# A graph-attention block whose prologue is rebuilt: first batch read at once, weights split in place, first keys stacked by halves

## The diff under test

The prologue is rewritten.
- All of the first batch's x is loaded by four transfers into the probability buffer and stays there. Statistics and normalisation read it there, without a second load.
- The weights are turned and split into the buffers in which they are used (`w_proj`, `w_v`, `w_out`) or, for later groups, into buffers that are not yet in use (`k_stack[:, 1]`, `o_in`, the second half of `q_stack`). The first group needs no reload. The stores to DRAM move from the prologue to the first 14 units, and so do the reloads for the second group.
- The normalised x is turned into `hT` by ScalarE (high part) and VectorE (low part), through four banks; GpSimd no longer splits it.
- The first group's keys are stacked half by half, each half as soon as it is in DRAM; only the first half of the queries is stacked before unit 0. The second half is stored at unit 2 and stacked from unit 9.
- The first two of four value pieces run ahead of the units. The second group's pieces start at unit 7 in place of 8.

The diff, cut to its core:

```diff
-    pieces = pieces_of(0, V, run(0, 2, 2, 2, 2)) + pieces_of(1, KQZ, run(8, 2, 3, 3, 1, 2, 1))
+    pieces = pieces_of(0, V[2:], run(0, 2, 2)) + pieces_of(1, KQZ, run(7, 2, 3, 3, 1, 3, 1))
...
-K_ROWS_AT = ((18, 18, 18, 22), (6, 10, 14, 18), (6, 10, 14, 18), (14, 18, 18, 22))
+K_ROWS_AT = ((18, 18, 22, 22), (6, 10, 14, 18), (6, 10, 14, 18), (14, 18, 18, 22))
...
+W_K, W_Q, W_V, W_O = range(4)
+FIRST = ((W_K, 0), (W_K, 1), (W_K, 2), (W_K, 3), (W_Q, 0), (W_Q, 1), (W_Q, 2), (W_Q, 3),
+         ("ln", 0), ("ln", 1), ("ln", 2), ("ln", 3), ("ln", 4), ("ln", 5), ("ln", 6), ("ln", 7), ("piece", 0), ("piece", 1),
+         (W_V, 0), (W_V, 1), (W_V, 2), (W_V, 3), ("piece", 2), ("piece", 3), ("piece", 4), ("piece", 5),
+         (W_O, 0), (W_O, 1), (W_O, 2), (W_O, 3), ("piece", 6))
+TURNED = tuple(what for what in FIRST if what[0] != "piece")
+STORES_AT = {2: ((W_K, 1), (W_K, 0), (W_Q, 1)), 3: ((W_Q, 0),), 8: ((W_K, 2), (W_Q, 2)), 12: ((W_K, 3), (W_Q, 3))}
+RELOADS_AT = {4: W_K, 5: W_Q}
+V_STORES_AT, V_RELOAD_AT, Q_STACK_AT = {7: 1, 13: 0}, 17, 9
...
+        v_stage = q_stack[:, :, HALF:N]
         w_raw = probT[:].rearrange("p h c n -> p (h c n)").rearrange("p (w o d) -> p w o d", w=4, o=DC)
+
+        x0 = prob[:].rearrange("p d n -> p (d n)").rearrange("p (t d) -> p t d", t=NT)
+
+        def qk_home(which, g):
+
+            if g == 0:
+                return w_proj[:, which].rearrange("p s c e -> p (s c e)")
+            if g == 3:
+                return o_in[:, which].rearrange("p s c e -> p (s c e)")
+            return k_stack[:, 1, 2 * (g - 1) + which, :]
+
+        def first_home(kind, i):
+
+            if kind == "ln":
+                return [hT[part][:, :, i * P:(i + 1) * P] for part in (HI, LO)]
+            if kind == W_O:
+                return [w_out[:, part, i, :] for part in (HI, LO)]
+            if kind == W_V:
+                half, pair = divmod(i, 2)
+                if half == 0:
+                    return [w_v[:, part, 2 * pair:2 * pair + 2, :].rearrange("p c e -> p (c e)") for part in (HI, LO)]
+                return [v_stage[:, 2 * part + pair, :] for part in (HI, LO)]
+            return [qk_home(kind, i)[:, part * DC * P:(part + 1) * DC * P] for part in (HI, LO)]
+
+        def bank_of(n):
+            return ps[:, 4 + n % 4, :] if n < len(BEFORE) else side_bank
...
-            def store_split_weights(i):
-                sp.wait_ge(s_whi, DC * (i + 1))
-                sp.wait_ge(s_wlo, DC * (i + 1))
-                if i < len(QK_WEIGHTS):
-                    for g in range(G):
-                        sp.dma_start(w_split[i, g].rearrange("p (s e) -> p s e", e=P),
-                                     w_stage[i][:, :, g * P:(g + 1) * P].bitcast(F32)).then_inc(s_wst, 16)
-                else:
-                    for half in range(VH):
-                        sp.dma_start(wv_split[half].rearrange("p (s e) -> p s e", e=VW),
-                                     w_stage[i][:, :, half * VW:(half + 1) * VW].bitcast(F32)).then_inc(s_wst, 16)
+            def store_qk_weights(which, g):
+
+                sp.wait_ge(s_flo, turned_until(which, g))
+                sp.dma_start(w_split[which, g], qk_home(which, g).bitcast(F32)
+                             ).then_inc(s_wst[which] if g < 2 else s_wst_late, 16)
+
+            def store_v_weights(half):
+                sp.wait_ge(s_flo, turned_until(W_V, 2 * half + 1))
+                kept = w_v[:].rearrange("p s c e -> p (s c e)") if half == 0 else v_stage
+                to = wv_split[half] if half == 0 else wv_split[half].rearrange("p (a e) -> p a e", e=HALF)
+                sp.dma_start(to, kept.bitcast(F32)).then_inc(s_wst_v[half], 16)
...
+            def stack_first_k(half, r):
+
+                cols = slice(half * HALF, (half + 1) * HALF)
+                sp.wait_ge(s_kdr, 16 * (half + 1))
+                sp.dma_start(k_stack[r * HD:(r + 1) * HD, 0, :, cols].bitcast(F32),
+                             k_split[:, r % 2, cols].rearrange("(h d) n -> d h n", d=HD)).then_inc(s_k0, 16)
...
+                if g == 1:
+                    sp.wait_ge(s_wst_late, 16 * 4)
...
-            load_x(0, 0)
-            load_x(0, 1)
+            for j in range(NT // 2):
+                sp.dma_start(x0[:, 2 * j:2 * j + 2, :],
+                             x[0, 2 * j * P:2 * (j + 1) * P, :].rearrange("(t p) d -> p t d", p=P)).then_inc(s_x0[j], 16)
             for i, w in enumerate(w_dram):
                 sp.dma_start(w_raw[:, i], w.rearrange("(o p) d -> p o d", p=P)).then_inc(s_wload[i], 16)
-                for t in (2 * i, 2 * i + 1):
-                    reload_x(0, t)
-            for n, kind, g, i in before_units():
-                if kind == "ln" and i % 2 == 0 and i // 2 <= len(QK_WEIGHTS):
-                    store_split_weights(i // 2)
-                if (kind, i) == ("ln", NT - 2):
-
-                    sp.wait_ge(s_wst, 16 * (len(QK_WEIGHTS) * G + VH))
-                    load_weights(0, 0)
-                    load_weights(1, 0)
-                    load_v_weights(0)
-                    load_adj(0)
-                    load_adj(1)
-                next_x(n, kind, g, i)
-                if kind in QK_WEIGHTS:
-                    store_split(n, kind, g, i)
-                    next_weights(n, kind, g, i)
+            load_adj(0)
+            load_adj(1)
+            for half in range(2):
+                store_split(KQZ.index(("k", half)), "k", 0, half)
                 for r in range(ROWS4):
-                    if kind == "q":
-                        stack_q(0, i, r)
-                    elif (kind, i) == ("k", 1):
-                        stack_k(0, r)
+                    stack_first_k(half, r)
+            store_split(KQZ.index(("q", 0)), "q", 0, 0)
+            for r in range(ROWS4):
+                stack_q(0, 0, r)
 
             for u in range(UNITS + TAIL + 1):
                 g, s = divmod(u, UPG)
                 b, ub = divmod(u, U)
                 if u % HPG == LEAD and u // HPG + 2 < TILES:
                     load_adj(u // HPG + 2)
+                if u == 2:
+                    store_split(KQZ.index(("q", 1)), "q", 0, 1)
+                for which, of in STORES_AT.get(u, ()):
+                    store_qk_weights(which, of)
+                if u in RELOADS_AT:
+                    which = RELOADS_AT[u]
+                    sp.wait_ge(s_wst[which], 16 * 2)
+                    sp.wait_ge(s_piece, KQZ.index((QK_WEIGHTS[which], 1)) + 1)
+                    load_weights(which, 1)
+                if u in V_STORES_AT:
+                    store_v_weights(V_STORES_AT[u])
+                if u == V_RELOAD_AT:
+                    sp.wait_ge(s_wst_v[0], 16)
+                    sp.wait_ge(s_piece, NUMBER["v", 0, NT // TPV - 1] + 1)
+                    load_v_weights(1)
+                if u == Q_STACK_AT:
+                    sp.wait_ge(s_wst_v[1], 16)
+                    for r in range(ROWS4):
+                        stack_q(0, 1, r)
...
-            tile_norm(0, 0)
+            for t in range(NT):
+                tile_norm(0, t)
             pool.wait_ge(s_mask, 1 + HPG)
-            for n, kind, g, i in before_units():
-                if kind == "ln" and i + 1 < NT:
-                    tile_norm(0, i + 1)
-                split(n, kind, g, i)
+            for n, (kind, i) in enumerate(KQZ):
+                split(n, kind, 0, i)
...
-                if part == 0 and n:
+                bank = bank_of(n)
+                if n < len(BEFORE):
+                    if kind in ("z", "v"):
+                        pe.wait_ge(s_evac, n)
+                    elif n >= 4:
+                        pe.wait_ge(s_evac, n - 3)
+                elif part == 0:
...
+                    if g == 0:
+                        pe.wait_ge(s_flo, turned_until("ln", (i + 1) * NT // 2 - 1))
+                        pe.wait_ge(s_flo, turned_until(which, 0))
...
+            def turn_first(j, kind, i):
+
+                out = ps[:, j % 4, :]
+                if j >= 4:
+                    pe.wait_ge(s_flo, j - 3)
+                if kind == "ln":
+                    pe.wait_ge(s_xn, i + 1)
+                else:
+                    pe.wait_ge(s_wload[kind], 16)
+                for c in range(DC):
+                    if kind == "ln":
+                        block = x0[:, i, c * P:(c + 1) * P]
+                    elif kind == W_O:
+                        block = w_raw[:, kind, c, i * P:(i + 1) * P]
+                    elif kind == W_V:
+                        ic = 2 * (i % 2) + c // 2
+                        block = w_raw[:, kind, 2 * (i // 2) + c % 2, ic * P:(ic + 1) * P]
+                    else:
+                        block = w_raw[:, kind, i, c * P:(c + 1) * P]
+                    mm = pe.transpose(out[:, c * P:(c + 1) * P], block, ident[:])
+                mm.then_inc(s_ft, 1)
...
-            for k in range(4 * DC):
-                w, ic = divmod(k, DC)
-                if ic == 0:
```

(155 more changed lines are left out.)

## The program it belongs to

```python
def ref(x, adj, Wq, Wk, Wv, Wo):        # x 8 x 1024 x 512, adj 8 x 1024 x 1024
    h = relu(layernorm(x))              # 16 heads of 32
    q, k, v = heads(h @ Wq.T), heads(h @ Wk.T), heads(h @ Wv.T)
    a = q @ k.T * 512 ** -0.5 + (adj + adj)
    a = where(any(a != 0, axis=-1), a, -inf)
    p = softmax(a)                      # nan -> 0
    return x + merge(p @ v) @ Wo.T
```

## Baseline

| what | value |
|---|---|
| time, median of 3 | 2825.66 us (2823.49 to 2826.49) |
| profiled execution | 2824.34 us, span 2822.6 us |
| TensorE busy | 2737.6 us, 97% of the span |
| VectorE busy | 2147.9 us, 76% |
| ScalarE busy | 1966.2 us, 70% |
| GpSimd busy | 745.5 us, 26% |
| DMA | 530.34 MB, mean 188 GB/s |
| chain that ended last | TensorE 88%, VectorE 8%, DMA 2% |
| TensorE busy by slice of 1/40 | 4 in the first, 7 in the second, then 9, and 8 in the last |

### One profiled run, no edit

How to read it: one execution, slowest core, us unless ns; L and a number is a source line. 1 busy time by engine, 2 the same in 40 slices (tenths; PEclk the granted TensorE clock), 3 DMA queues, 4 the chain that set the end, 5 groups by cost and what they waited for, 6 DMA issues and landing times.

```text
span 2822.6 us, 60517 instructions
## 1 busy us (share of the span) xinstructions
PE 2737.6 (97%) x23360; PEld 2213.6 (78%) x23360; DVE 2147.9 (76%) x4165; ACT 1966.2 (70%) x3537; POOL 745.5 (26%) x1078
## 2 busy tenths in 40 slices
PE   4799999999999999999999999999999999999998
PEld 3588688887888778788788888888788887888776
DVE  2487877778778777877778777778877878777785
ACT  2476877677777777777777677777777777777674
POOL 3231314122241222413223132322214122231100
PEclk7899999999999999999999999999999999999999
DMA  7576655677566856768557685577855687565762
GB/s 260 142 214 197 163 161 166 197 222 206 163 185 194 236 169 173 207 182 241 162 166 204 201 238 156 159 212 207 231 164 161 193 230 200 164 191 151 199 182 68
DMA packets 280476, 530.34 MB, mean 188 GB/s; under 512 B 21632, under 2 KB 119936, under 8 KB 278144
## 3 DMA queue, kind: packets, MB, share of 16 engines
q1 hardware_dynamic: 280192, 526.47, 65.6%
HBM read 404.75 MB, written 121.63 MB: 186 GB/s over the span
## 4 chain that ended last, share of the span: by engine, by line
PE 88%; DVE 8%; DMA 2%; issue 1%; ACT 1%; POOL 0%; SPq 0%; POOLq 0%; DVEq 0%
PE ps L627 28%; PE ps L642 16%; PE ps L617 15%; PE ps L671 12%; PE ps L680 7%; PE ps L704 6%; DVE prob L816 4%; DVE probT L826 2%; PE ps L687 2%; DMA x_ln<-in_x 1%; PE ps L652 1%; PE ps L692 1%; DVE o_norm L891 1%; DMA q_split<-qf 0%; DVE x_res L881 0%
## 5 line engine op out<-in xcount | busy, mean ns | idle before, releaser
L816 DVE CUSTOM_DVE_ANT_0 prob<-ps,adj_sb 128x1024 f32<-128x1024 f32 x1024 | 1249.0, 1221 | 282.9 <-PE ps L617 272.6
L747 ACT ACTIVATE prob<-prob,neg_max 128x1024 f32<-128x1024 f32 x1024 | 1181.0, 1153 | 201.5 <-DVE neg_max L816 200.1
L627 PE MATMUL ps<-ident,prob 128*128 128x128 f32 x8192 | 1082.5, 274 | 16.1 <-DVE probT L826 8.8
L627 PEld LDWEIGHTS ps<-ident,prob 128*128 128x128 f32 x8192 | 945.6, 140 | 184.9 <-issue 33.5
L826 DVE COPY probT<-ps 128x512 f32<-128x512 f32 x1024 | 702.8, 686 | 302.2 <-PE ps L642 181.3
L756 ACT COPY probT<-ps 128x512 f32<-128x512 f32 x1024 | 598.4, 584 | 373.8 <-PE ps L627 278.1
L617 PE MATMUL ps<-k_stack,q_stack 128*128 128x512 f32 x2048 | 662.2, 404 | 19.1 <-DMA q_stack<-q_split 18.6
L642 PE MATMUL ps<-probT,v_sb 128*32 128x256 f32 x8192 | 468.6, 381 | 0.0
L671 PE MATMUL ps<-hT_hi,w_proj 128*128 128x512 f32 x1024 | 443.4, 437 | 2.5 <-ACT raw L773 1.6
L617 PEld LDWEIGHTS ps<-k_stack,q_stack 128*128 128x128 f32 x2048 | 357.2, 189 | 75.1 <-issue 18.6
L642 PEld LDWEIGHTS ps<-probT,v_sb 128*32 128x32 f32 x8192 | 253.1, 110 | 200.3 <-issue 46.5
(11 more groups left out here) (70 smaller groups left out, 1821.7 us busy)
## 6 DMA issues: line engine op xcount, KB each, us to landing
adj_sb<-in_adj SPq DMA_DIRECT2D x256, 512.0 KB, 4.4
k_stack<-k_split SPq DMA_DIRECT2D x128, 512.0 KB, 8.1
q_stack<-q_split SPq DMA_DIRECT2D x256, 256.0 KB, 5.6
x_ln<-in_x SPq DMA_DIRECT2D x132, 256.0 KB, 4.3
w_proj<-w_split SPq DMA_DIRECT2D x64, 512.0 KB, 4.0
k_split<-kf SPq DMA_DIRECT2D x64, 512.0 KB, 3.9
q_split<-qf SPq DMA_DIRECT2D x64, 512.0 KB, 5.8
o_split<-o_hl SPq DMA_DIRECT2D x120, 256.0 KB, 6.3
```

The source lines that it names most:

```text
L627: mm = pe.transpose(ps[:, 4 + half, c * P:(c + 1) * P], prob[:, u % DEEP, (4 * half + c) * P:(4 * half + c + 1) * P], ident[:])
L747: act.activation(prob[:, u % DEEP, :], prob[:, u % DEEP, :], ACT.Exp, bias=neg_max[:, n % 2, u % PAIR:u % PAIR + 1], scale=-1.0, accum_out ...
L816: dve.tensor_tensor_reduce(prob[:, u % DEEP, :], ps[:, 2 * (u % 2):2 * (u % 2) + 2, :].rearrange("p h m -> p (h m)"), adj_sb[:, tile % 2, ...
```

## On the chip

Change in run time: -1.4%.

The changed kernel takes 2784.91 us (median of four runs, 2782.15 to 2786.99) against 2826.07 us for the kernel before: ratio 0.9856, 95% interval 0.9844 to 0.9869, or 41 us less. The predicted time was 2789 us, the range 2779 to 2801. The profiled execution took 2784.69 us and spans 2782.9 us, 39.7 us less than the span before.

The account below looks back on a forecast made before the run. Before unit 0 a chain of transfers and small steps was taken to bind the kernel, after it TensorE. 2825.7 - 38 (earlier unit 0) - 5 (value pieces) + 6 (stall) = 2789 us, range 2779 to 2801.

Parts of the forecast that it names:

- a chain of small steps and transfers ahead of the first unit: Before unit 0: transfers and small steps, not TensorE, bind the kernel; first score matmul starts at 96.71 us.
- The estimate of 38 us: Prologue: the new, shorter chain brings unit 0 to about 59 us, 38 us earlier.
- The sixteen turned blocks: Prologue: 8 blocks of Wk and Wq and 8 of x, 16 x 0.72 us, stretched to about 28 us.
- the second read of x: Prologue: the first score matmul stands behind it; the change takes it out of the chain, within the 38 us.
- GpSimd's splits: Prologue: with the key stores (3.07 us each) they bring the second key half to DRAM at about 44 us.
- the weight stores and the reload: Prologue: the change takes them out of the chain before unit 0, part of the 38 us.
- two value pieces: Unit stream: four parts of about 1.44 to 2.11 us of TensorE leave it, some 5 us more gained.
- the moved transfers stall TensorE by about 6 us at unit 7: Unit 7: second group's weights return only after a store issued at unit 2 lands; about 6 us lost.
- the moved transfers might hold up units 7 to 20: Rival: in one in-order queue with adjacency loads, they give back the 43 us; about 2832 us; chance of slower 0.03.

## Looking back

### Why the prediction was right

The time, 2784.91 us, fell inside the range of 2779 to 2801 us, 4 us below the forecast of 2789 us, and the account had the right parts, though not all of them. The main cause of the 41 us is that the first attention unit (one row tile of 128 for one head) starts 38.8 us earlier (97.94 to 59.18 us), while nearly all that follows is bound by TensorE and takes as long as before to within a few us. Of the 38.8 us, 34.9 us are won before the first key projection, and 19.6 us of these in the phase that normalises, turns and splits the first batch of x, which a second read of x and GpSimd's splitting had held up, each by itself.

- That the kernel before was held by a chain of small steps and transfers ahead of the first unit, and not by TensorE there: right. The estimate of 38 us was right to 0.8 us, in part by luck, since two errors cancel: the first key matmul was expected at about 28 us and started at 23.92 us, and from there to the first scores, expected at about 59 us, it took 34 us (to 57.95 us) and not 31. The sixteen turned blocks took 12.2 us (0.76 us each) and were not stretched, TensorE's granted clock being 1.00 from 10 to 40 us, where the kernel before had 0.56 to 0.78; the first twelve key matmuls took 2.75 us in the changed kernel and 4.94 us before.
- What the forecast did not name: 15.3 of the 34.9 us were won ahead of the first turned tile of x (33.54 to 18.23 us). Before, the statistics read x through the two-tile buffer, and VectorE split the weight blocks only behind them, so TensorE waited 10.97 us in the midst of turning weights. With x read at once the statistics end 9.2 us earlier (22.25 to 13.03 us), and fewer weight blocks stand between them and x. This is read from the two traces; the first read was not put back alone.
- That the second read of x was what stood in the chain: half of it. The phase that normalises, turns and splits the first batch fell from 25.3 to 5.7 us, and it had two limits side by side. With the second read put back alone unit 0 starts 14.0 us later (2796.24 us in all), and with GpSimd put back as the splitter alone, x read once, 13.9 us later (2798.38 us). Had the change done only one of the two, about a third of the gain would have been missing. The prediction named GpSimd's splits only for the keys.
- That the weight stores and the reload were on the chain: not as a step of their own. With the eight stores of key and query weights put back ahead of unit 0, unit 0 moves by 1.4 us and the time is level, 2786.74 us. But in that run x is read once. In the kernel before the stores stood in the queue beside the second read of x, which took 4.1 us a transfer (median of 256 KB) there and 2.7 us when put back without the stores; how much of the gain is theirs by this way no run shows. The reload alone was not tried; in the trace before, the first key matmul was released by the last tile of x. The order of the weights counts for a little: with all sixteen blocks turned ahead of x, in place of eight, unit 0 is 3.0 us later.
- That two value pieces (projections that give the values, four parts of 1.44 to 2.11 us) leaving the unit stream give about 5 us: 3.7 us in the trace up to unit 28. With the pieces back beside the units, and the second group's pieces back at unit 8, the lead at unit 31 is 3.2 us smaller. Only the first of the two is out of the units' way; the second runs between the scores of units 1 and 2 and costs 2.4 us there.
- That the moved transfers stall TensorE by about 6 us at unit 7, for the second group's weights: right that something would be lost, wrong in place and size, and the 4 us by which this term was too large are nearly all of the distance between forecast and measured time. No stall shows at unit 7: the reloads were issued from 76.5 us on, transfers of this kind landed after 4.4 us (median), and TensorE took up the second group's key weights at 81.1 us without a wait. The loss is 2.0 us, at unit 32. There SyncE, which issues its transfers in program order, holds the last two query transfers that unit 32 needs behind a store of the third group's keys; that store waits for a transfer into k_stack, which took 12.35 us against a median of 8.1 us. Which of the moved transfers is to blame is not settled: it shrinks to 0.4 us when the stores go back into the prologue, but to 0.2 us as well when only the first group's keys are stacked whole. The change also moved one key stacking transfer from unit 18 to 22; that was not tried alone.
- That the moved transfers might hold up units 7 to 20 so long that all is given back (2832 us): it did not happen. The DMA was busy at 91 to 96% from 80 to 120 us, and the lead still grew from 41.20 us at unit 9 to 42.46 us at unit 28.

By these terms 38.8 + 3.7 - 2.0 = 40.5 us; aligned unit by unit, the changed kernel's trace is ahead by 40.55 us at unit 120. Of the 2.0 us by which this then shrinks up to the last unit, in unchanged code, no cause was found; in the profiled executions of the other variants it shrinks by 0.5 to 4.3 us.

The Trainium skill, page "GPSIMD Engine Reference", section 4.1, "Engine selection", advises VectorE for elementwise work on a tile, with GpSimd about twice as slow for operations with two inputs. The trace agrees: the low part of a 128x512 tile took 1.26 us on GpSimd before and 0.69 us on VectorE after, which reads the turned tile where it stands.

### What to carry to other kernels

In a prologue, write down the milestones (data there, first projection, first unit) in both traces and look at which phase shrank; a phase can have two limits side by side, here a read and an engine, and then removing one gives only part. Moving transfers out of the prologue into a stretch where TensorE is full is not a gain by itself: 4 MB of stores moved there won 1.4 us at the first unit, the wait at unit 32 was 1.6 us longer with them, and the time was level. Where two kernels share their units, align them unit by unit: this separates 2 us won or lost at one place from the slip over the rest, which was 0.5 to 4.3 us in the executions here.

### What the runs showed that was not expected

- A TensorE that is fed in the prologue ran at the higher clock as well. Its granted clock was 0.50 (1.2 GHz, the lower of its two levels) from 40 to 60 us before, where it was busy for 6.63 of the 20 us, and 1.00 (2.4 GHz) from 10 to 40 us after, where it was busy for 25.83 of the 30 us; with GpSimd put back as the splitter it fell to 0.50 from 30 to 40 us, after TensorE had been busy for 2.80 us of the ten before. In these three kernels the first twelve key matmuls took 4.94, 2.75 and 4.46 us.
- With the first group's keys stacked whole, four transfers of 512 KB, each into 32 partitions of k_stack and issued one right behind the other, took 8.1 us each (median), and a query store of 512 KB issued beside them took 12.1 us; a store of keys of the same size with nothing beside it took 3.1 us.
- The wait of unit 32 for its queries depends on how transfers fall. From unit 31 to 36 the lead shrank by 2.0 us in the changed kernel, by 0.4 us with the weight stores put back into the prologue, by 0.9 us with the value pieces put back beside the units, by 0.2 us with the first keys stacked whole, by 1.6 and 1.7 us with GpSimd as the splitter or the second read of x put back, and by 4.3 us with all weights turned first.
